# Three edits to a four-layer attention kernel: the place of two input loads in the DMA queue, the last two items, and the last norm taken batch by batch

### What is the reference?

```python
# heads of L0, L2, LC, L3: 16, of 8 features each
scores = jnp.einsum('bhse,bhte->bhst', qh, kh) / scale
attn = jax.nn.softmax(scores, axis=-1)
ctx = jnp.einsum('bhst,bhte->bhse', attn, vh)
out = cat @ Wo + bo
x = q + out                       # q is the layer's own input x
mu = jnp.mean(x, axis=-1, keepdims=True)
var = jnp.mean((x - mu) ** 2, axis=-1, keepdims=True)
return (x - mu) * jax.lax.rsqrt(var + LN_EPS) * gamma + beta
...
x = L0(x, ctx); x = L1(x, ctx); x = L2(x, ctx); x = L3(x, ctx, ctx)
```

### What does the change do?

There are three edits. First, on the sync queue the loads of `x` and of the weight rows (`wrow`) are written behind the stacks of batches 4 to 7 of the first layer instead of ahead of them. Second, the last two items leave the common steps after the score matmuls: the transposed scores of the second half of item 31 are made right behind those of the first half, in banks 0 and 1, the values of item 31 go to bank 2 and each half of them waits only for its own exponent, and the rest of items 30 and 31 is written out in `pe_end`, `act_end` and at the end of VectorE's program, values in front of divisions. Third, the last norm is done for one batch at a time: `scaled` computes (x - mean) * gamma as soon as the statistics are there, `output` multiplies by the reciprocal deviation and adds beta, GpSimd makes that deviation per batch in steps 29 to 36, and each store waits for its own batch.

```diff
@@ -213,8 +213,10 @@
         def probs_of(n, half):
             return probs[:, 2 * (n % 2) + half, :]
 
+        LAST = N_ITEM - 1
+
         def o_bank(n):
-            return bank(6 + n % 2)
+            return bank(2 if n == LAST else 6 + n % 2)
 
         def m_turned(n):
             return bank(3)[:, 0:P // 2].bitcast(BF16)
@@ -281,7 +283,14 @@
             for what, count in FREED.get((n, half), []):
                 e.wait_ge(what, count)
 
+        def t_bank(n, half):
+
+            return 0 if (n, half) == (LAST, 1) else 4
+
         def T_ready(e, n, half):
+            if (n, half) == (LAST, 1):
+                e.wait_ge(sem("max_done"), 2 * LAST + 1)
+                return
             if n == 0 and half == 0:
                 e.wait_ge(sem("maskbc"), 3)
                 e.wait_ge(*L0.mm_done("q_rest", 2))
@@ -316,10 +325,10 @@
         def pe_scores(e, n, half, m, mhalf):
 
             if m is not None:
-                M, b = layer(m), m % B
+                M, b, tb = layer(m), m % B, t_bank(m, mhalf)
                 T_ready(e, m, mhalf)
                 for c, r, rows, i in heads(mhalf):
-                    e.matmul(bank(4 + r)[:, bt(c)], ks[M.slot][rows, i, bt(b)], qs[rows, i, bt(b)],
+                    e.matmul(bank(tb + r)[:, bt(c)], ks[M.slot][rows, i, bt(b)], qs[rows, i, bt(b)],
                              start=(c == 0), stop=False, skip_group_check=True)
                 if M is L2:
                     pe_mask(e, 4, 1, False)
@@ -327,7 +336,7 @@
                 for i in range(4):
                     for a in range(2):
                         j = 2 * mhalf + a
-                        mm = e.matmul(bank(4 + a)[:, bt(i)], sel[rg(j), i, :], mrow[rg(j), m % 2, :],
+                        mm = e.matmul(bank(tb + a)[:, bt(i)], sel[rg(j), i, :], mrow[rg(j), m % 2, :],
                                       start=False, stop=True, skip_group_check=True)
                 mm.then_inc(sem("T_mm"), 1)
             if n is not None:
@@ -345,9 +354,10 @@
             e.transpose(m_turned(n), mp[:, n % 2, :], identB[:, :]).then_inc(sem("mT_mm"), 1)
 
         def pe_V(e, n):
-            e.wait_ge(sem("exp_done"), 2 * n + 2)
+            if n != LAST:
+                e.wait_ge(sem("exp_done"), 2 * n + 2)
             e.wait_ge(sem("vpad_in"), n + 1)
-            if n >= 2:
+            if n >= 2 and n != LAST:
                 e.wait_ge(sem("z_read"), n - 1)
             if n == 0:
                 e.wait_ge(sem("k_raw"), 3)
@@ -358,6 +368,8 @@
             if n == B + 1:
                 e.wait_ge(*L2.mm_done("q_rest", 4))
             for half in range(2):
+                if n == LAST:
+                    e.wait_ge(sem("exp_done"), 2 * n + 1 + half)
                 for a in range(2):
                     for c in range(4):
                         pt = probs_of(n, half)[:, bt(2 * c + a)]
@@ -385,6 +397,8 @@
             for s in steps:
                 n, n1, n2 = at(s, lo, hi), at(s - 1, lo, hi), at(s - 2, lo, hi)
                 n3, n4 = at(s - 3, lo, hi), at(s - 4, lo, hi)
+                if n2 == LAST:
+                    break
                 pe_scores(e, n, 0, n2, 1)
                 ahead(s)
                 if n1 is not None:
@@ -395,6 +409,8 @@
                 if n4 is not None:
                     pe_z(e, n4)
                 pe_scores(e, n, 1, n1, 0)
+                if n1 == LAST:
+                    pe_scores(e, None, 1, LAST, 1)
                 if n3 is not None:
                     pe_onT(e, n3)
                 odd(s)
@@ -402,6 +418,25 @@
                     pe_V(e, n2)
 
 
+        def pe_end(e):
+
+            pe_z(e, LAST - 2)
+            pe_V(e, LAST)
+            pe_back(e, LAST - 1)
+            pe_back(e, LAST)
+            pe_onT(e, LAST - 1)
+            pe_onT(e, LAST)
+            pe_z(e, LAST - 1)
+            pe_z(e, LAST)
+
+        def act_end(e):
+
+            act_exp(e, LAST, 1)
+            act_osum(e, LAST - 1)
+            act_osum(e, LAST)
+            act_onT(e, LAST - 1)
+            act_onT(e, LAST)
+
         def act_mrow(e, n):
             e.wait_ge(sem("mT_mm"), n + 1)
             if n >= 2:
@@ -412,7 +447,7 @@
             e.wait_ge(sem("T_mm"), 2 * n + half + 1)
             if n >= 2:
                 e.wait_ge(sem("V_mm"), n - 1)
-            e.activation(probs_of(n, half), bank(4, 2), ACT.Exp, scale=layer(n).scale)\
+            e.activation(probs_of(n, half), bank(t_bank(n, half), 2), ACT.Exp, scale=layer(n).scale)\
              .then_inc(sem("exp_done"), 1)
 
         def act_osum(e, n):
@@ -1019,10 +1056,10 @@
             for p in range(3):
                 stack_dma(e, L0, "k", 2, 2, p)
                 stack_dma(e, L0, "q", 2, 2, p)
+            stack_up(e, L0, "k", 4, 4)
+            stack_up(e, L0, "q", 4, 4)
             e.dma_start(x[:, :, :], x_d).then_inc(sem("in_x"), 16)
             e.dma_start(wrow[:, :], wrow_d.partition_broadcast(P)).then_inc(sem("in_rows"), 16)
-            stack_up(e, L0, "k", 4, 4)
-            stack_up(e, L0, "q", 4, 4)
             e.dma_start(wcol[:, :], wcol_d).then_inc(sem("in_cols"), 16)
             e.dma_start(wmat[:, c2:c3], wmat_d[:, c2:c3]).then_inc(sem("in_a1"), 16)
             e.dma_start(wmat[:, c3:N_MAT], wmat_d[:, c3:N_MAT]).then_inc(sem("in_w2"), 16)
@@ -1051,7 +1088,7 @@
             for p in range(4):
                 stack_up(e, L3, "q", 2 * p, 2)
             for b in range(B):
-                e.wait_ge(sem("out_ready"), b // 2 + 1)
+                e.wait_ge(sem("out_ready"), b + 1)
                 e.dma_start(out_d[b], xn[:, b, :]).then_inc(sem("stored"), 16)
             e.wait_ge(sem("stored"), 16 * B)
 
@@ -1140,8 +1177,8 @@
                     pool_resid(e, "FF", "b_ff", b, 2, "stats_LC", b + 2)
                 if 24 <= s <= 30 and s % 2 == 0:
                     pool_resid(e, "L3", "bo_3", s - 24, 2, "ff_read", (s - 24) // 2 + 1)
-                if 30 <= s <= 36 and s % 2 == 0:
-                    pool_rstd(e, "N3", "L3", "ln", 1e-5, s - 30, 2)
+                if 29 <= s <= 36:
+                    pool_rstd(e, "N3", "L3", "ln", 1e-5, s - 29, 1)
 
             def behind2(s):
                 if s in (9, 11):
@@ -1352,6 +1389,7 @@
             pe_proj(e, L2, "k", 4, 2, 7)
             pe_proj(e, L2, "q", 4, 2, 7, PAIR)
             pe_attn(e, range(10, 37), B, N_ITEM, even2, odd2, ahead2)
+            pe_end(e)
 
         @block.scalar
         def _(e):
@@ -1496,6 +1534,7 @@
                     act_p1(e, L3, "q", s - 24, 2)
 
             act_attn(e, range(9, 37), B, N_ITEM, even2, odd2, first2)
+            act_end(e)
 
         @block.vector
         def _(e):
@@ -1626,13 +1665,18 @@
                 if 23 <= s <= 29 and s % 2:
                     dve_ff(e, (s - 23) // 2)
 
-            def output(b0):
-                bs, n = slice(b0, b0 + 2), b0 // 2
-                dve_xn(e, "N3", "ln", b0, 2)
-                e.wait_ge(sem("xn_N3"), b0 + 2)
-                e.tensor_tensor(xn[:, bs, :], xn[:, bs, :], row("g_3", 2), ALU.mult).then_inc(sem("aff3"), 1)
-                e.wait_ge(sem("aff3"), n + 1)
-                e.tensor_tensor(xn[:, bs, :], xn[:, bs, :], row("b_3", 2), ALU.add).then_inc(sem("out_ready"), 1)
+            def scaled(b):
+                e.wait_ge(sem("stats_L3"), b + 1)
+                e.scalar_tensor_tensor(out=xn[:, b, :], in0=x[:, b, :], scalar=stats[:, b, 0:1],
+                                       in1=row("g_3")[:, 0, :], op0=ALU.subtract, op1=ALU.mult)\
+                 .then_inc(sem("scaled3"), 1)
+
+            def output(b):
+                e.wait_ge(sem("rs_N3"), 2 * b + 2)
+                e.wait_ge(sem("scaled3"), b + 1)
+                e.scalar_tensor_tensor(out=xn[:, b, :], in0=xn[:, b, :], scalar=rstd[:, b:b + 1],
+                                       in1=row("b_3")[:, 0, :], op0=ALU.mult, op1=ALU.add)\
+                 .then_inc(sem("out_ready"), 1)
 
             def odd2(s):
                 if s == 9:
@@ -1656,8 +1700,8 @@
                 if 22 <= s <= 28 and s % 2 == 0:
                     for c in (2, 3):
                         dve_relu(e, (s - 22) // 2, c)
-                if 31 <= s <= 37 and s % 2:
-                    output(s - 31)
+                if 29 <= s <= 36:
+                    output(s - 29)
 
             def late(s):
                 if 21 <= s <= 27 and s % 2:
@@ -1668,13 +1712,26 @@
                     any_p2(e, LC, "q", s - 15, 2)
 
             def end_of_even(s):
+                if 29 <= s <= 36:
+                    scaled(s - 29)
                 if 24 <= s <= 30 and s % 2 == 0:
                     dve_rest(e, L3, "q", s - 24, 2, 2)
                     any_p2(e, L3, "q", s - 24, 2)
 
-            for s in range(9, 38):
+            for s in range(9, 34):
                 dve_attn(e, [s], B, N_ITEM, even2, odd2, first2, end_of_even)
                 late(s)
+            dve_z(e, LAST - 2)
+            scaled(B - 3)
+            dve_norm(e, LAST - 1)
```

(8 more changed lines are left out.)

### What does the profiler show before the change?

The page is one execution under the profiler, slowest core; times in us unless marked ns, Lnnn a source line. Parts: engine busy times, 40 slices in busy tenths (PEclk is TensorE's granted clock), DMA queues, the critical chain, the costliest instruction groups (busy, mean ns, idle before and its releaser), DMA issues.

```text
span 344.3 us, 10347 instructions
## 1 busy us (share of the span) xinstructions
PE 301.9 (88%) x4157; PEld 217.2 (63%) x4157; DVE 236.6 (69%) x479; ACT 213.2 (62%) x463; POOL 93.3 (27%) x261
## 2 busy tenths in 40 slices
PE   6899999987989989988988899899879987997771
PEld 3535657765868768866765666665547765675550
DVE  5665488349887566767766568877886657766855
ACT  4477678756786776886755666467655544555650
POOL 4025353110310000001414634523533305314131
PEclk9999999999999999999999999999998999999997
DMA  6979700000000000001320324412330011011001
GB/s 195 235 221 254 299 4 2 2 2 0 2 2 2 2 0 2 2 0 43 82 64 24 86 78 123 113 49 78 95 98 10 4 48 48 2 48 48 18 18 30
DMA packets 26735, 20.93 MB, mean 61 GB/s; under 512 B 3256, under 2 KB 25664, under 8 KB 26432
## 3 DMA queue, kind: packets, MB, share of 16 engines
q1 hardware_dynamic: 23360, 18.24, 19.0%
q10 hardware_dynamic: 3328, 2.04, 2.1%
HBM read 6.11 MB, written 0.52 MB: 19 GB/s over the span
## 4 chain that ended last, share of the span: by engine, by line
PE 56%; ACT 14%; DVE 11%; DMA 6%; issue 5%; POOL 4%; ACTq 2%; SPq 1%; POOLq 0%
PE psum L364 7%; ACT probs L867 5%; PE psum L740 4%; PE psum L337 4%; PE psum L322 4%; PE psum L825 4%; PE psum L330 4%; PE psum L791 4%; PE psum L766 4%; PE psum L592 3%; ACT probs L875 3%; DMA qs<-part_q 3%; PE psum L986 2%; PE psum L802 2%; PE psum L817 2%
## 5 line engine op out<-in xcount | busy, mean ns | idle before, releaser
L489 DVE TENSOR_REDUCE maxs<-psum 128x8 f32<-128x1024 f32 x64 | 77.6, 1215 | 39.4 <-PE psum L337 29.4
L415 ACT ACTIVATE probs<-psum 128x1024 f32<-128x1024 f32 x64 | 65.7, 1026 | 38.5 <-PE psum L330 26.0
L364 PE MATMUL psum<-probs,vpad 128*32 128x128 f32 x1024 | 35.4, 280 | 0.0
L867 ACT ACTIVATE probs<-psum,maxs 128x128 f32<-128x128 f32 x128 | 34.9, 392 | 0.5 <-DVE maxs L916 0.5
L364 PEld LDWEIGHTS psum<-probs,vpad 128*32 128x32 f32 x1024 | 26.6, 111 | 12.0 <-issue 6.1
L550 POOL TENSOR_SCALAR rstd<-stats 128x2 f32<-128x2 f32 (+1 forms) x19 | 4.3, 225 | 100.7 <-DVE stats L516 100.6
L322 PE MATMUL psum<-qs,ks 64*128 64x128 bf16 x512 | 25.6, 220 | 6.7 <-ACT probs L415 6.7
L337 PE MATMUL psum<-ks,qs 64*128 64x128 bf16 x512 | 25.4, 219 | 6.9 <-DVE rest_q L666 2.7
L926 DVE TENSOR_REDUCE mres<-probs 128x8 f32<-128x1024 f32 x16 | 19.5, 1218 | 12.6 <-ACT probs L867 12.6
L916 DVE TENSOR_REDUCE maxs<-psum 128x8 f32<-128x1024 f32 x16 | 19.5, 1221 | 11.7 <-PE psum L791 11.7
L467 POOL CAST mp<-maxs 128x16 bf16<-128x16 f32 x32 | 6.7, 209 | 76.4 <-DVE maxs L489 76.0
(11 more groups left out here) (159 smaller groups left out, 626.1 us busy)
## 6 DMA issues: line engine op xcount, KB each, us to landing
qs<-part_q SPq DMA_DIRECT2D x63, 64.0 KB, 2.0
ks<-part_k SPq DMA_DIRECT2D x30, 128.0 KB, 2.4
ks<-part_k SPq DMA_DIRECT2D x36, 64.0 KB, 2.2
wmat<-in_wmat SPq DMA_DIRECT2D x1, 1856.0 KB, 10.8
qs<-part_q ACTq DMA_DIRECT2D x21, 64.0 KB, 2.2
wmat<-in_wmat SPq DMA_DIRECT2D x1, 1024.0 KB, 6.6
qs<-part_q SPq DMA_DIRECT2D x6, 128.0 KB, 4.2
wrow<-in_wrow SPq DMA_DIRECT2D x1, 704.0 KB, 6.6
```

Source lines behind the costliest of these rows:

```text
L364: mm = e.matmul(o_bank(n)[rg(c), bt(half)], vpad[:, n % 2, 4 * half + c, G * a:G * a + G], pt, start=(a == 0), stop=(a == 1), skip_group_c ...
L415: e.activation(probs_of(n, half), bank(4, 2), ACT.Exp, scale=layer(n).scale)\
L489: e.tensor_reduce(maxs[:, n % 2, 8 * half:8 * half + 8], bank(2 * half, 2).rearrange("p (h k) -> p h k", k=P), AX.X, ALU.max, negate=True)\
L867: ins = e.activation(probs[:, half, bt(s)], bank(2 * half, 2)[:, bt(s)], ACT.Exp, bias=maxs[:, b % 2, 8 * half + s:8 * half + s + 1])
```

### How long did it take before?

| | before |
|---|---|
| median of 3 runs | 347.83 us (347.32 to 348.21) |
| profiled execution, its time | 346.19 us |
| profiled execution, its span | 344.3 us |
| PE busy | 301.9 us (88%) |
| DVE busy | 236.6 us (69%) |
| ACT busy | 213.2 us (62%) |
| POOL busy | 93.3 us (27%) |
| chain that ended last | PE 56%, ACT 14%, DVE 11%, DMA 6%, issue 5%, POOL 4% |

### Faster or slower?

Slower: a run takes 1.8% more time than it did.

The changed kernel took 354.34 us, the median of 10 runs (352.26 to 358.7), beside 347.87 us for the kernel before (346.39 to 355.49). The ratio is 1.018, with a 95% interval of 1.0141 to 1.0219: it is slower by 6.5 us. The prediction had 349.0 us with a range up to 350.9: the direction was right, but only 1.2 us of slowdown were forecast.

A forecast was written before the change was run, and what follows sets the result against it. TensorE was taken to set the pace in the first layer, a latency chain through single small operations at the end. The sum was 347.8 + 4.8 - 3.6 = 349.0 us, range 346.2 to 350.9.

The forecast's parts named there:

- The wait in the first layer: First layer, turn of item 3's maxima: late rows delay GpSimd's split, TensorE stands 3.7 to 5.7 us, taken as 4.8.
- The clock after the wait: First layer, matmuls behind TensorE's wait: the prediction named no clock term; its loss there was the 4.8 us stand alone.
- The stacks gain nothing: First layer, stack DMAs ahead of the loads: no gain, as their queue waits for VectorE's last part of k anyway.
- The norm by batches costs 0.1 us: Steps 29 to 32: the norm by batches shifts VectorE by tenths either way, taken as 0.1 us lost.
- The end gains 3.7 us: End of the kernel: shorter latency chain through single small operations, together about 3.7 us less.
- The four terms of the forecast: End: item 31's values 1.4 us earlier, residual add's 0.8 delay gone, row operations 2.3 instead of 3.5, last store 0.4.

### Why the forecast had the direction right and the size wrong

An item is one batch in one of the attention layers, 32 in all; the turn of its maxima is the small matmul with which TensorE transposes the row maxima that GpSimd has split. The lag is how much later such a turn starts than in the kernel before.

The main cause of the slowdown is that the two loads now land late and GpSimd, which runs in order, waits for them ahead of work that TensorE needs. With only the loads moved the kernel took 356.5 us (ratio 1.0256, 1.0167 to 1.0345); with only the new end and norm it took 346.7 us (ratio 0.9986, 0.9948 to 1.0024). And the loads act by one path: with the loads late but GpSimd's bias add written behind the split of item 3's maxima, the kernel took 346.3 us instead of 354.3. In the profile of the changed kernel GpSimd waits 7.44 us for the rows, the split comes late, TensorE stands 5.00 us, and then works at half clock until 47 us, 2.4 us more.

**The wait in the first layer: right.** The forecast was that the weight rows would land at 36 to 37.9 us, that GpSimd's add, memset and split would follow, and that TensorE would stand 3.7 to 5.7 us, taken as 4.8. The rows were issued at 31.78 us and landed 5.3 us later, the turn started at 41.55 instead of 36.67 us, 4.9 us late.

**The clock after the wait: missed.** The forecast took the loss of the first layer as the wait alone, with nothing for the matmuls behind it. TensorE had been busy and then stood 5.00 us; its granted clock was 0.53 from 40 to 42 us and 0.50 until 46, which is the 1.2 GHz level, and was back at 1.00 by 48 us, after it had worked again. The lag was 4.9 us at item 3 and 7.3 at item 4. With dummy matmuls in the gap the clock stayed at 1.00 and the lag stayed at 5.65 us from item 3 to item 4 and on, though the DMA engines moved 431 GB/s there. The kernel took 349.3 us then, of which the first layer explains 1.7 us of gain. So the term that was missing in the first layer is 2.4 us. The Trainium skill, "TensorE: Matmul & The Clock Gate", Part 1, says that the clock of the array is gated by how busy it has lately been and has an idle level of 1.2 GHz and a busy one of 2.4. The trace agrees: the levels are 0.50 and 1.00, and filling the gap removed the fall.

**The stacks gain nothing: right, to 0.2 us.** The DMAs that stack the parts of q and k of batches 4 to 7, now ahead of the loads, were to bring no gain. The score matmuls of item 4 start at 36.15 us in the changed kernel and 36.34 in the one before, and with the bias add out of the way the late loads gave no measurable gain over the loads in place (346.3 and 346.7 us).

**The norm by batches costs 0.1 us: wrong.** This term was put down as tenths either way, without a line of the trace. It lost 2.7 us between the turns of the maxima of items 27 and 31 in the changed kernel, and 2.3 with the loads in place. The new first operation of the norm, 0.35 us on VectorE, is written between the statistics and the rest of q, the last part of q that VectorE makes before TensorE can go on; TensorE's wait there went from 1.01 to 1.41 us, and the clock fell, for 10 us in the changed kernel and 7 with the loads in place. Each of the four kernels profiled with this order and nothing in this gap has the wait of 1.41 us and a fall there, of 4 to 10 us, and both with the old norm have no fall. These are single profiles. With the operation written behind the step's second maxima the wait was 1.01 us, no fall, and the kernel took 343.15 us (ratio 0.9858, 0.9794 to 0.9922). With dummy matmuls in the gap instead, the fall went too and the loss was 0.8 us: so about 1.5 us are the clock and 0.8 the longer chain to the maxima, though the median of that kernel (346.12 us) does not show it.

**The end gains 3.7 us: right in kind, 2.8 in size.** (The four terms of the forecast add up to 3.8.) From the turn of item 31's maxima to the end of the span it is 12.4 us instead of 15.2. The parts: the last norm from the residual add takes 2.3 instead of 3.5 us, as forecast, and the last store no longer waits behind its pair's other one, 0.4, as forecast. The value matmuls of item 31 end 5.7 us after the turn before and 4.7 after, 1.0 earlier and not 1.4. And the last residual add was to lose its whole delay of 0.8 us, but kept 0.6: item 31's projection ends at 347.17 and the add starts at 347.78, as VectorE is still at batch 6's statistics and the first operation of its norm.

The sum in the profiles: 7.3 in the first layer, 0.6 drift up to item 27, 2.7 in the last layer, 2.8 back at the end, together 7.8 us, which is the difference of the spans (352.1 and 344.3). The medians differ by 6.5 us. Beside the forecast of 1.2 us, 2.5 us are missing in the first layer, 2.6 in the norm by batches, 0.9 in the end, and 0.6 is drift. The 0.6 and the differences of up to 2.3 us around 240 and 257 us were not put down to any edit. Five of the eight profiles, the one of the kernel before too, show a fall of the clock in that part, after waits of TensorE of 1.55 to 2.45 us; what decides whether one comes stays open.

### What carries over to other kernels?

A load that is "not needed yet" is needed by the first instruction that waits for it, and on an in-order engine by everything written behind that instruction: follow the late load through that engine to the busiest one, and put the waiting work behind what the busiest engine needs. When a stall of TensorE is priced, price also the matmuls behind it at half clock: here a lag of 4.9 us became 7.3, and in a stretch that already had short waits 0.4 us more went with a loss of 2.3. A cheap operation taken out of a batch and put into the steps belongs behind the operations of the step for which other engines wait, not where its input is first ready.

### What did the runs show of the hardware?

The granted clock fell not only behind a 5 us gap but in a stretch with short waits of which none was over 1.41 us: in the kernel with the loads in place and the new end and norm, TensorE was busy 2.33 of 4.00 us from 313 to 317 us, with waits of 1.41 and 1.02 us that ended at 315.07 and 317.76, and ran at 0.51 from 317 to 324. The same stretch with waits of 1.01 and 1.03 us kept the full clock. But the length of the one wait does not decide alone: near 256 us a wait of 1.55 us was followed by half clock with the loads late and the bias add behind the split, and by the full clock with the first operation of the norm written behind the maxima. And the price of half clock differs with the work behind: 2.4 us for a fall of 7 us in the first layer, where the part behind the wait was all matmuls, and about 1.5 us for a fall of 7 us in the last layer, where TensorE also waited for other engines.
